# Running maximum over relations in the four-head relational layer, with the next layer's attention columns as row sums on VectorE

## Chip, cores and metric

The kernel runs on one core of one Trainium2 chip. It is one long program: seven graph layers with feed-forward parts between them, on 625 nodes of 768 features. The metric is its time on the device in microseconds, the median of several runs.

## The reference, cut to what matters

The change is in the last pair of graph layers, two relational attention layers with three relations each. The first has four heads of 192 columns (layer 5 of the kernel), the second one head of 768 (layer 6).

```python
def rgat_conv(x, W, q, k, b, src, dst, etype, heads, out_ch, n_nodes):
    xr = jnp.einsum('nd,rdf->rnf', x, W)          # one projection per relation
    oi, oj = xr[etype, dst], xr[etype, src]
    alpha = jax.nn.leaky_relu(oi @ q + oj @ k, 0.2)
    m = jax.ops.segment_max(alpha, dst, num_segments=n_nodes)
    e = jnp.exp(alpha - m[dst])
    z = jax.ops.segment_sum(e, dst, num_segments=n_nodes)
    a = e / (z[dst] + 1e-16)
    msg = (a[:, :, None] * oj.reshape(-1, heads, out_ch)).reshape(-1, heads * out_ch)
    return jax.ops.segment_sum(msg, dst, num_segments=n_nodes) + b
h = jax.nn.elu(rgat_conv(x, W1, q1, k1, b1, ...))   # layer 5: 4 heads
out = rgat_conv(h, W2, q2, k2, b2, ...)             # layer 6: 1 head
```

The softmax of a node runs over the edges of all three relations together: one maximum, one sum.

## The kernel before, in words

**How the work is cut.** The 625 nodes are T = 5 tiles of 125 rows, the 768 features K = 6 blocks of 128. The edges are dense 625 x 625 tables in DRAM, one for each relation: a `mask` (0 or a very negative number) and edge counts `ct`. Matrices of full precision are split into a high and a low part (`Wh`/`Wl`, `xTh`/`xTl`, `hl`/`Pl` for attention columns), and a product is three matmuls. Each engine runs its own list of instructions in the order in which the code is written (`gnn_pe` L1438, `gnn_act` L1474, `gnn_dve` L1523, `gnn_pool` L1576, and `gnn_sp` for the transfers); semaphores tie them together. TensorE writes to eight banks in a ring; `open_job` waits until the last reader of the next bank has let it go (`frees`). Weights come through a ring of four slots, `Wraw` (`load_raw`).

**Attention columns.** The scores of a relation are x·(W·k) and x·(W·q), so the columns W·k and W·q are folded from the weights first (`wq_pe`). For each of the 18 tiles (3 relations, 6 blocks) TensorE transposes the tile (`turn`, L788, six transposes), ScalarE copies it (`wq_act`), TensorE multiplies it with the attention vectors (`product`, L799), ScalarE takes the high part, and VectorE the low part from the same bank (`wq_dve`, L881), which frees the bank. Layer 5 does this ahead of everything else; the normalization of its input stands in `gnn_dve` behind the first three low parts. The fold of layer 6, by `early = {6: {(5, 0): (0, 1, 2)}}`, stands in layer 5's relation 0, behind its projection. Its columns go to `W1`, 2 for each tile, and layer 6 splits them (`wq_split_act`).

**Layer 5 before.** TensorE: fold, transposes of the normalized rows, column products of relations 0 and 1 (`col_pe`, two jobs for each relation), first job of relation 0's projection (`lin_pe`, L1124, ten jobs for a relation), score transposes (`acT_pe`), the column product of relation 2, the other projection jobs, layer 6's fold, limits (`turnrow_pe`, L1018), aggregation (`agg_pe`, L1316: 100 matmuls of 194 columns). Then twice limits, projection, aggregation. The scores of source nodes go from `col_pe`'s banks to `rows` (`col_act`), and from there GpSimd spreads a row over 128 partitions (`broadcast`, L1055) into one of four buffers. VectorE adds each to the mask and takes the maximum of each row (`max_dve`, L1078): 4 heads x 5 tiles for each relation, 60 in all, for which the mask tables of the three relations follow one another in one buffer. `na_dve` and `m_dve` (L1100 to L1111) make one maximum `mm` of all relations and from it the limits `Rc` of each relation; `spread_dve` (L1005, L1007) lays them out in a buffer that `wq_pe` also uses, so it waits for the last product; TensorE transposes them, ScalarE copies them to `rows` (`turnrow_act`, L1027), and GpSimd broadcasts two rows for each head.

**Probabilities.** For each of 20 (head, tile) pairs ScalarE makes two exponentials (`p_act_first`, L1237, L1242; the first to `n1_row`, a ring of four rows, two of which lie in the mask's buffer), VectorE takes the larger (L1270) and multiplies with the counts (L1286), and `agg_pe` reads the result. `agg_dve` copies the first relation's sums to `tok` and `dn` (denominator) and adds those of the later relations (L1373 to L1379). Beside them ScalarE and GpSimd split the next relation's weights (`split_act` L893, `split_pool` L911). `fin_dve` divides, L1399.

## Time and profile before

| | |
|---|---|
| runs | 2079.43, 2083.86 (median), 2088.44 us |
| profiled execution | 2071.51 us, span of the trace 2069.8 us |
| granted TensorE clock, mean | 0.869 |
| TensorE busy | 1675.5 us (81% of the span) |
| VectorE busy | 1259.2 us (61%) |
| ScalarE busy | 926.5 us (45%) |
| GpSimd busy | 391.9 us (19%) |

The shares are means over the whole program. Layer 5 is about 373 us of it, and its stages have different limits, so it is read by stretches: for each the busy time of every engine, the granted clock, and what the waiting engine waited for. Of a line in a timeline, the first two numbers are start and duration in us, and the bracket is the idle time before it and what ended that.

### The profile page before, as it was taken

How to read it: one execution, taken by the hardware profiler on the slowest of the kernel's cores; microseconds unless marked ns; L12 is line 12 of the kernel's file. 1: busy time of each engine (PE TensorE's matmuls, PEld its weight loads, DVE VectorE, ACT ScalarE, POOL GpSimd, SP SyncE). 2: the span in 40 equal slices, each digit the busy share in tenths (PEclk: the TensorE clock that was granted, in tenths of full speed). 3: DMA queues.
4: the chain of work that ended last, by engine and by line, in shares of the span. 5: the costliest groups of instructions: out<-in, count | busy, mean ns of one | idle time of the engine just before them, and what ended most of it. 6: DMA issues, size and time to landing. Idle time of an engine off the chain costs nothing. (4 is left out here: it accounts for less than half of the span.)

```text
span 2069.8 us, 27034 instructions
## 1 busy us (share of the span) xinstructions
PE 1675.5 (81%) x9648; PEld 1585.6 (77%) x9648; DVE 1259.2 (61%) x2452; ACT 926.5 (45%) x1614; POOL 391.9 (19%) x453
## 2 busy tenths in 40 slices
PE   7788668887499884999999297999877997779952
PEld 6787568886489784888888296999877997579951
DVE  6878627459852444788988625551738457443365
ACT  6687435325342322777777223234226544233301
POOL 0000032231113331111110212202204230242200
PEclk9999769798698985999999698988858998789985
DMA  3000120100101034899999401225140202111100
GB/s 87 1 16 1 50 95 1 50 23 16 54 16 57 5 91 182 304 373 365 370 380 342 119 1 35 62 79 158 36 133 22 55 16 59 54 49 47 50 1 37
DMA packets 94146, 201.40 MB, mean 97 GB/s; under 512 B 26932, under 2 KB 41450, under 8 KB 94014
## 3 DMA queue, kind: packets, MB, share of 16 engines
q1 hardware_dynamic: 85796, 180.84, 25.6%
q0 software_dynamic: 3808, 13.37, 2.9%
q10 hardware_dynamic: 4410, 5.47, 0.8%
q8 instruction: 78, 1.28, 0.3%
q14 instruction: 54, 0.44, 0.1%
...
## 5 line engine op out<-in xcount | busy, mean ns | idle before, releaser
L1124 PE MATMUL bank<-Wh,xTh 128*125 128x384 f32 x660 | 225.0, 341 | 1.6 <-DVE xTl L615 1.6
L1124 PE MATMUL bank<-Wh,xTl 128*125 128x384 f32 x660 | 223.6, 339 | 0.0
L1124 PE MATMUL bank<-Wl,xTh 128*125 128x384 f32 x660 | 223.5, 339 | 0.0
L326 PE MATMUL bank<-bc 125*125 125x313 bf16 (+1 forms) x1200 | 177.4, 310 | 40.9 <-DVE bc L371 28.4
L326 PEld LDWEIGHTS bank<-bc 125*125 125x125 bf16 x1200 | 166.4, 143 | 51.5 <-DVE bc L371 31.7
L1316 PE MATMUL bank<-h_full,P_full 125*125 125x194 f32 x1000 | 179.3, 341 | 32.5 <-DVE P_full L1286 11.3
L1316 PEld LDWEIGHTS bank<-h_full,P_full 125*125 125x125 f32 x1000 | 172.8, 196 | 39.1 <-issue 22.0
L1078 DVE CUSTOM_DVE_ANT_0 tmp<-mask,bc 125x625 f32<-125x625 bf16 x125 | 117.0, 936 | 102.8 <-POOL bc L1055 54.7
L911 POOL TENSOR_TENSOR Wl<-Wraw,Wh 128x768 fp32r<-128x768 f32 x66 | 126.5, 1940 | 197.4 <-ACT Wh L893 168.9
L1055 POOL PARTITION_BROADCAST bc<-rows x75 | 83.2, 1109 | 371.5 <-ACT rows L1027 118.7
L799 PEld LDWEIGHTS bank<-att,tmp 128*128 128x128 f32 x720 | 128.0, 276 | 10.3 <-ACT tmp L855 10.3
L799 PE MATMUL bank<-att,tmp 128*128 128x8 f32 (+1 forms) x720 | 125.7, 309 | 9.9 <-ACT tmp L855 9.9
L1124 PEld LDWEIGHTS bank<-Wh,xTh 128*125 128x125 f32 x660 | 123.3, 187 | 2.3 <-DVE xTl L615 1.9
L596 PE MATMUL bank<-ident,tok 125*128 125x125 f32 x300 | 57.7, 377 | 81.8 <-issue 67.3
L1124 PEld LDWEIGHTS bank<-Wl,xTh 128*125 128x125 f32 x660 | 123.3, 187 | 0.0
L1124 PEld LDWEIGHTS bank<-Wh,xTl 128*125 128x125 f32 x660 | 123.0, 186 | 0.0
L1270 DVE TENSOR_TENSOR tmp<-tmp 125x625 f32<-125x625 f32 x64 | 55.4, 866 | 109.1 <-ACT tmp L1242 109.1
L855 ACT ACTIVATE tmp<-bank 128x384 f32<-128x384 f32 x120 | 54.1, 494 | 146.9 <-PE bank L788 111.3
L596 PEld LDWEIGHTS bank<-ident,tok 125*128 125x128 f32 x300 | 54.5, 209 | 85.0 <-issue 78.7
L1332 PE MATMUL bank<-hh,Ph 125*125 125x386 f32 (+1 forms) x300 | 105.0, 350 | 16.1 <-DVE hl L1178 12.8
L788 PE MATMUL bank<-ident,Wraw 128*128 128x128 f32 x360 | 66.8, 349 | 56.9 <-DMA Wraw<-in_L_gnn_W_dram 36.7
L369 DVE TENSOR_SCALAR bc<-tmp,rows 125x625 bf16<-125x625 f16 x240 | 90.5, 388 | 28.8 <-PE bank L326 28.1
...
## 6 DMA issues: line engine op xcount, KB each, us to landing
...
```

The source lines that it names most:

```text
L326: m = pe.matmul(jobs[t][0:Q, 0:w], hot_d[:, g % RING, t * Q:(t + 1) * Q], hot_s[:, g % RING, 0:w], start=first, stop=g == g1)
L369: m = v.tensor_scalar(hot_d[:, g % RING, 0:N], iot16, e_dst[:, c], None, ALU.is_equal)
L596: m = pe.transpose(ps[:, j * Q:(j + 1) * Q], tok[:, t, k * 128:(k + 1) * 128], ident[0:Q, 0:Q])
L788: m = pe.transpose(ps[:, j * 128:(j + 1) * 128], raw((src, l.i, r, k))[:, 0, f * 128:(f + 1) * 128], ident[:, :])
L799: m = pe.matmul(ps[:, 400:400 + n2], wt_buf(l, r, k, b)[:, j * 128:(j + 1) * 128], att[:, l.att, f, 0:n2], start=f == 0, stop=f == K - 1)
L911: g.tensor_tensor(Wl[:, k * D:(k + 1) * D], raw(("w", l.i, r, k))[:, 0, :], Wh[:, k * D:(k + 1) * D].bitcast(F32), ALU.subtract).then_inc( ...
L1055: g.partition_broadcast(bc[:, (n % 4) * N:(n % 4 + 1) * N], rows[h32:h32 + 1, slot * N:(slot + 1) * N], 128).then_inc(*pool_event(bcg, key))
L1078: m = v.tensor_tensor_reduce(out=ttile(0)[0:Q, :], in0=mask[:, t, :], in1=brow(("as", l.i, r, h)), scale=1.0, scalar=-3e38, op0=ALU.add, o ...
L1124: m = pe.matmul(ps[0:Q, 0:HD], s_[:, k, t * Q:(t + 1) * Q], m_[:, k * D + hf * HD:k * D + (hf + 1) * HD], start=k == 0 and n == 0, stop=k ...
L1270: v.tensor_tensor(n1, n1, ttile(2 + s_par(l, r, h, s))[0:Q, :], ALU.max).then_inc(*pd.at((l.i, r, h, s)))
L1316: m = pe.matmul(banks[d][0:Q, 0:l.C + 2], prow(Pfull, s)[:, d * Q:(d + 1) * Q], hfull[0:Q, c:c + l.C + 2], start=s == 0, stop=s == T - 1)
L1332: m = pe.matmul(banks[d][0:Q, 0:w], prow(s_, s)[:, d * Q:(d + 1) * Q], m_[0:Q, c:c + w], start=s == 0 and n == 0, stop=s == T - 1 and n == 2)
```

## The change

**Layer 6's fold** leaves TensorE: `early` is empty for layer 6. A column W·k is a sum over each row of the tile times k, so `fold_dve` makes it on VectorE with one `tensor_tensor_reduce` of 128 x 768 (multiply, add, result in one column of `W1`), two for each tile. The tiles come through a second ring, four slots in `P_full`; k and q come broadcast into a plain view of a low-part buffer (`hl_f`). SyncE issues the 18 tiles between those of layer 5's own fold, two tiles behind. VectorE runs the two row sums of tile n ahead of layer 5's own low part of tile n - 2; the normalization stands behind tile 6.

**Layer 5 goes relation by relation**: projection of relation r, column product and score transposes of relation r + 1, limits of r, aggregation of r. VectorE does the maxima of relation r only, and `m_running_dve` makes the limits from the maximum over the relations up to r. When a later relation raises it, ScalarE makes the kept share exp(old maximum - new maximum) (`keep_act`), and `agg_dve` multiplies what was summed before with it while it adds. GpSimd's score broadcasts of relation r + 1 stand behind the weight splits of relation r. Two of the four `n1_row` buffers leave the mask's buffer, so that the mask of relation r + 1 can come during relation r.

On TensorE, at the end of relation 0's projection, before: the last tile of layer 6's fold (L788, L799), limits (L1018), aggregation (L1316), the limits of relation 1, its projection.

```order
L788 MATMUL bank<-ident,Wraw 128x128 x6
L799 MATMUL bank<-att,tmp 128x2 x18
L1018 MATMUL bank<-ident,tmp 97x125 x10
L1316 MATMUL bank<-h_full,P_full 125x194 x100
L1018 MATMUL bank<-ident,tmp 97x125 x10
L1124 MATMUL bank<-Wh,xTh 125x384
L1124 MATMUL bank<-Wl,xTh 125x384
```

The same place now (line numbers of the changed kernel), with the last matmuls of relation 1's column product (L988), its score transposes (L1024), relation 0's limits (L1076), the aggregation (L1411), and relation 1's projection (L1217).

```order
L988 MATMUL bank<-xTh,hl 98x312
L988 MATMUL bank<-xTl,hl 98x312
L988 MATMUL bank<-xTh,Pl 98x312
L1024 MATMUL bank<-ident,h_low_plain 125x98 x5
L1076 MATMUL bank<-ident,tmp 97x125 x10
L1411 MATMUL bank<-h_full,P_full 125x194 x100
L1217 MATMUL bank<-Wh,xTh 125x384
```

The fold's transposes and products are gone from here, the column product and score transposes of relation 1 have come, and the aggregation is followed by a projection in place of limits.

On VectorE, at layer 5's own fold, before: statistics of the input (L563 to L576), three low parts (L881), normalization (L581), the other low parts.

```order
L563 BN_STATS st<-x 125x6 x10
L567 BN_AGGR mv<-st 125x2 x5
L570 TENSOR_SCALAR sd<-mv 125x5
L881 TENSOR_TENSOR Pl<-bank,hl 128x4x2 x3
L576 RECIPROCAL rs<-sd 125x5
L581 TENSOR_SCALAR tok<-x,mv,rs 125x768 x5
L881 TENSOR_TENSOR Pl<-bank,hl 128x4x2 x15
```

Now, in the middle of the same fold: row sums (L818; the second row of each is the write of the summed column) and layer 5's low parts (L929).

```order
L818 ISA rows,W<-P_full,h_low_plain 128x768
L818 ISA W 128x1
L929 TENSOR_TENSOR Pl<-bank,hl 128x4x2
L818 ISA rows,W<-P_full,h_low_plain 128x768
L818 ISA W 128x1
```

Two row sums have come ahead of each low part; six stand ahead of the first.

On VectorE, behind the maxima, before: the steps of `na_dve` and `m_dve` for all three relations.

```order
L994 TENSOR_SCALAR na<-ac 125x20 x3
L1100 TENSOR_TENSOR mt<-Am,ac 125x20
L1103 SCALAR_TENSOR_TENSOR mm<-mt 125x20
L1100 TENSOR_TENSOR mt<-Am,ac 125x20
L1103 SCALAR_TENSOR_TENSOR Am<-mt 125x20
L1107 TENSOR_TENSOR mm<-mm,Am 125x20
L1100 TENSOR_TENSOR mt<-Am,ac 125x20
L1103 SCALAR_TENSOR_TENSOR Am<-mt 125x20
L1107 TENSOR_TENSOR mm<-mm,Am 125x20
L1110 TENSOR_TENSOR Rc<-mm,ac 125x20
L1111 SCALAR_TENSOR_TENSOR Rc<-ac,mm 125x20
```

Now, behind relation 0's maxima alone (the first row is the write of the last of them): `na_dve` (L1052), `m_running_dve` (L1182 to L1201), and the spread of its limits (L1063, L1065).

```order
L1138 ISA Am 125x1
L1052 TENSOR_SCALAR na<-ac 125x20
L1182 TENSOR_TENSOR mt<-Am,ac 125x20
L1184 SCALAR_TENSOR_TENSOR mt<-mt 125x20
L1188 COPY mm<-mt 125x20
L1196 TENSOR_SCALAR mt<-mm 125x20
L1198 TENSOR_TENSOR mt<-mt,mm 125x20
L1200 TENSOR_TENSOR Rc<-mt,ac 125x20
L1201 SCALAR_TENSOR_TENSOR Rc<-ac,mt 125x20
L1063 COPY tmp<-Rc 125x5x96
L1065 COPY tmp<-Rc 125x5
```

The steps of relations 1 and 2 have moved behind the maxima of their own relation, which stand behind the aggregation of the relation before.

The diff, cut to its core:

```diff
-                for r in range(l.R):
-                    load_q(l, r)
+            if l.i == 5:
+                fold_rows_sp(sp)
+                tiles = [(r, k) for r in range(l.R) for k in range(K)]
+                for n, (r, k) in enumerate(tiles):
+                    load_q(l, r, [k])
+                    if n >= 2:
+                        fold_tile_sp(sp, *tiles[n - 2])
+                for r, k in tiles[-2:]:
+                    fold_tile_sp(sp, r, k)
...
+                        if l.i == 5:
+                            for z, rz, k in q[4:]:
+                                load_q(z, rz, [k])
+                            load_mask(1)
+                        else:
+                            load_mask(1)
+                            load_mask(2)
                     elif l.i > 0 and l.att is not None:
                         load_mask(0)
                 else:
                     load_counts(r)
+                    if l.i == 5 and r + 1 < l.R:
+                        load_mask(r + 1)
...
-        early = {6: {(5, 0): (0, 1, 2)}}
+        early = {6: {}}
...
+        def fold_tile(r, k):
+            return Pfull[:, (r * K + k) % 4 * D:((r * K + k) % 4 + 1) * D]
+
+        def att_row(which):
+            return hl_f[:, 2304 + which * D:2304 + (which + 1) * D]
...
+        def fold_tile_sp(sp, r, k):
+            n = r * K + k
+            if n >= 4:
+                sp.wait_ge(*fold.after(((n - 4) // K, (n - 4) % K, 1)))
+            sp.dma_start(fold_tile(r, k), w_src(L[6], r, k)).then_inc(*row_in[n % 4].at((r, k), 16))
+
+        def fold_dve(v, r, k):
+            v.wait_ge(*row_in[(r * K + k) % 4].after((r, k)))
+            if r == 0 and k == 0:
+                v.wait_ge(*att_in.after("rows"))
+                v.wait_ge(*done.after(("f2", "logits")))
+            for which in range(2):
+                c = (r * K + k) * 2 + which
+                if c > 0:
+                    v.wait_ge(*fold.after(((c - 1) // 2 // K, (c - 1) // 2 % K, (c - 1) % 2)))
+                v.tensor_tensor_reduce(out=rows[:, 0:D], in0=fold_tile(r, k), in1=att_row(which), scale=1.0, scalar=0.0,
+                                       op0=ALU.mult, op1=ALU.add, accum_out=W1[:, c:c + 1]).then_inc(*fold.at((r, k, which)))
...
+        def score_rows(l, r):
+            if l.i == 5:
+                return hl_f[:, 2304:2304 + N]
+            return rows[:, (r % 2) * N:(r % 2 + 1) * N]
+
         def col_act(a, l, r):
-            m1, slot = col_width(l), r % 2
-            if r > 1:
+            m1 = col_width(l)
+            if l.i == 5 and r == 0:
+                a.wait_ge(*fold.after((REL - 1, K - 1, 1)))
+            if l.i == 5 and r > 0:
+                a.wait_ge(*bcg.after(("as", l.i, r - 1, l.H - 1)))
+                a.wait_ge(*done.after(("acT", l.i, r - 1)))
...
+                    if l.i == 5 and r > 0:
+                        v.wait_ge(*pl.after((l.i, r - 1, l.H - 1, T - 1)))
...
+        def m_running_dve(v, l, r):
+            H = l.H
+            score_d = ac[:, r, :, H:2 * H]
+            v.wait_ge(*agv.after((l.i, "A", r, H - 1, T - 1)))
+            v.tensor_tensor(mt[:, :, 0:H], Am[:, r, :, 0:H], score_d, ALU.add).then_inc(*agv.at((l.i, "q", r)))
+            v.wait_ge(*agv.after((l.i, "q", r)))
+            v.scalar_tensor_tensor(mt[:, :, 0:H], mt[:, :, 0:H], SLOPE, mt[:, :, 0:H], ALU.mult, ALU.max).then_inc(
+                *agv.at((l.i, "l", r)))
+            v.wait_ge(*agv.after((l.i, "l", r)))
+            if r == 0:
+                v.tensor_copy(mm[:, :, 0:H], mt[:, :, 0:H]).then_inc(*agv.at((l.i, "m", r)))
+            else:
+                v.tensor_tensor(Am[:, r, :, 0:H], mm[:, :, 0:H], mt[:, :, 0:H], ALU.max).then_inc(*agv.at((l.i, "new", r)))
+                v.wait_ge(*agv.after((l.i, "new", r)))
+                v.tensor_tensor(keep[:, r, :, 0:H], mm[:, :, 0:H], Am[:, r, :, 0:H], ALU.subtract).then_inc(*scale_in.at(r))
+                v.wait_ge(*scale_in.after(r))
+                v.tensor_copy(mm[:, :, 0:H], Am[:, r, :, 0:H]).then_inc(*agv.at((l.i, "m", r)))
+            v.wait_ge(*agv.after((l.i, "m", r)))
+            v.tensor_scalar(mt[:, :, 0:H], mm[:, :, 0:H], NEG / 100, -NEG, ALU.is_lt, ALU.mult).then_inc(*agv.at((l.i, "no edge", r)))
+            v.wait_ge(*agv.after((l.i, "no edge", r)))
+            v.tensor_tensor(mt[:, :, 0:H], mt[:, :, 0:H], mm[:, :, 0:H], ALU.add).then_inc(*agv.at((l.i, "limit", r)))
+            v.wait_ge(*agv.after((l.i, "limit", r)))
+            v.tensor_tensor(Rc[:, r, 0, :, 0:H], mt[:, :, 0:H], score_d, ALU.subtract)
+            v.scalar_tensor_tensor(Rc[:, r, 1, :, 0:H], score_d, -SLOPE, mt[:, :, 0:H], ALU.mult, ALU.add).then_inc(
+                *agv.at((l.i, "R", r)))
+
+        def keep_act(a, r):
+            a.wait_ge(*scale_in.after(r))
+            a.activation(keep[:, r, :, :], keep[:, r, :, :], ACT.Exp).then_inc(*scale_out.at(r))
...
+            if l.i == 5 and i >= 2:
+                return (hl_f[0:Q, 2304 + N:2304 + 2 * N], Pl_f[0:Q, 2304:2304 + N])[i - 2]
...
+                        if l.i == 5:
+                            part_kept = keep[:, r, d, part:part + 1]
+                            v.wait_ge(*scale_out.after(r))
+                            v.scalar_tensor_tensor(dn[:, d, den:den + 1], dn[:, d, den:den + 1], part_kept, ps[0:Q, w:w + 1],
+                                                   ALU.mult, ALU.add)
+                            v.scalar_tensor_tensor(tok[:, d, c0:c0 + w], tok[:, d, c0:c0 + w], part_kept, ps[0:Q, 0:w],
+                                                   ALU.mult, ALU.add).then_inc(*frees(key, agr, (l.i, r, d, part)))
+                            continue
...
-                    if r < 2:
+                    if r < (1 if l.i == 5 else 2):
                         col_pe(pe, l, r)
             for r in range(l.R):
                 jobs = [(t, hf) for t in range(T) for hf in range(2)]
+                if l.i == 5:
+                    lin_pe(pe, l, r, jobs[:1])
+                    if r == 0:
+                        acT_pe(pe, l, 0)
+                    lin_pe(pe, l, r, jobs[1:])
+                    if r + 1 < l.R:
+                        col_pe(pe, l, r + 1)
+                        acT_pe(pe, l, r + 1)
+                    for z, rz in early_at(l, r):
+                        wq_pe(pe, z, rz)
+                    for w in range(2):
+                        turnrow_pe(pe, ("R", w, l.i, r), Rc[:, r, w, :, :], w, l, agv.after((l.i, "R", r)))
+                    agg_pe(pe, l, r)
+                    continue
...
+                if l.i == 5:
+                    ahead = 2 * T
+                    for t, hf in jobs:
+                        lin_act(a, l, r, t, hf)
+                        if r == 0 and (t, hf) == (0, 0):
+                            acT_act(a, l, 0)
+                    if r + 1 < l.R:
+                        col_act(a, l, r + 1)
+                        acT_act(a, l, r + 1)
...
+            if l.i == 5:
+                tiles = [(r, k) for r in range(l.R) for k in range(K)]
+                for n in range(len(tiles) + 2):
+                    if n < len(tiles):
+                        fold_dve(v, *tiles[n])
+                    if n > 1:
+                        wq_dve(v, l, tiles[n - 2][0], [tiles[n - 2][1]])
+                    if n == K:
+                        norm_apply_dve(v, l.turn, turn_norm[l.turn][1])
+            elif l.att is not None:
                 wq_dve(v, l, 0, range(K // 2))
-            if l.turn in turn_norm:
+            if l.i != 5 and l.turn in turn_norm:
                 norm_apply_dve(v, l.turn, turn_norm[l.turn][1])
...
             for r in range(l.R):
+                if l.i == 5:
+                    max_dve(v, l, r)
+                    na_dve(v, l, r)
+                    m_running_dve(v, l, r)
...
                         split_pool(g, l, r + 1, next_weights(l, r, h * T + s))
                 for n in (T, T + 1):
                     if l.H == 1:
                         split_pool(g, l, r + 1, next_weights(l, r, n))
+                if l.i == 5 and r + 1 < l.R:
+                    scores(r + 1)
```

## Rows read from the trace of the kernel before

**Rows 1.** Table by stretches of layer 5: length, busy us (instructions), granted clock, DMA share.
```profile
core 0: us, PE busy (x) PEld busy (x) DVE busy (x) ACT busy (x) POOL busy (x), PEclk, DMA share, GB/s
1371.80:1423.60 51.80, 49.86 (x326) 49.60 (x324) 13.30 (x44) 20.58 (x55) 1.44 (x40) 0.71 0.51 150
1430.60:1441.10 10.50, 10.46 (x73) 10.46 (x74) 0.00 (x0) 4.74 (x8) 10.46 (x6) 1.00 0.62 153
1441.10:1479.80 38.70, 38.57 (x233) 38.24 (x233) 20.95 (x45) 6.81 (x24) 9.38 (x9) 1.00 0.14 51
1479.80:1550.40 70.60, 52.97 (x326) 52.86 (x324) 35.52 (x96) 18.22 (x55) 4.30 (x4) 0.62 0.38 112
1550.40:1561.40 11.00, 2.40 (x11) 2.10 (x11) 2.80 (x6) 7.55 (x12) 3.63 (x4) 0.50 0.00 0
1561.40:1602.40 41.00, 36.87 (x200) 35.80 (x200) 38.90 (x75) 28.38 (x40) 17.32 (x10) 0.92 0.07 22
1602.40:1604.50 2.10, 1.05 (x10) 1.04 (x10) 1.38 (x7) 0.36 (x1) 0.00 (x0) 1.00 0.65 178
1604.50:1636.90 32.40, 31.82 (x184) 31.50 (x182) 7.65 (x9) 12.74 (x25) 5.82 (x6) 1.00 0.23 60
1636.90:1675.80 38.90, 35.24 (x200) 34.39 (x200) 34.73 (x69) 25.89 (x36) 19.06 (x8) 0.96 0.08 23
1675.80:1710.20 34.40, 32.82 (x190) 32.53 (x190) 8.97 (x16) 13.16 (x25) 5.81 (x6) 1.00 0.06 21
1710.20:1744.70 34.50, 33.57 (x200) 32.71 (x200) 28.74 (x69) 21.65 (x30) 2.61 (x2) 1.00 0.05 15
```

**Rows 2.** Timeline of VectorE, 1448 to 1550: start, us, operation [idle before <-releaser].
```profile
1448.79 0.81 DVE L1078 CUSTOM_DVE_ANT_0 tmp<-mask,bc 125x625 f32<-125x625 bf16 x1 [18.20 <-POOL bc L1055]
...
1468.22 0.81 DVE L1078 CUSTOM_DVE_ANT_0 tmp<-mask,bc 125x625 f32<-125x625 bf16 x1
...
1527.10 0.18 DVE L1103 SCALAR_TENSOR_TENSOR mm<-mt 125x20 f32<-125x20 f32 x1
...
1549.71 0.46 DVE L1005 COPY tmp<-Rc 125x480 f32<-125x480 f32 x1 [20.49 <-PE bank L799]
```

**Rows 3.** Timeline of GpSimd behind the fold.
```profile
1430.63 10.88 POOL L911 TENSOR_TENSOR Wl<-Wraw,Wh 128x768 fp32r<-128x768 f32 x6 [57.05 <-ACT Wh L893]
1447.81 0.95 POOL L1055 PARTITION_BROADCAST bc<-rows  x1 [6.30 <-issue]
```

**Rows 4.** Timeline of ScalarE ahead of relation 0's exponentials.
```profile
1555.34 1.28 ACT L1237 ACT_TABLE_LOAD   x1 [2.13 <-issue]
```

**Rows 5.** Groups of VectorE by line and shape, 1370 to 2070: busy us, mean ns.
```profile
L1379 DVE TENSOR_TENSOR tok<-tok,bank 125x192 f32<-125x192 f32 x40 | 13.4, 349 | 0.0
...
L1399 DVE SCALAR_TENSOR_TENSOR tok<-tok,rd,bb 125x192 f32<-125x192 f32 x20 | 6.7, 410 | 0.0
```

**Rows 6.** Timeline of GpSimd behind relation 0's aggregation.
```profile
1611.39 0.95 POOL L1055 PARTITION_BROADCAST bc<-rows  x1 [9.60 <-issue]
```

**Rows 7.** Timeline of VectorE: first low parts, and row sums of the last stage.
```profile
1379.25 0.23 DVE L881 TENSOR_TENSOR Pl<-bank,hl 128x8 fp32r<-128x8 f32 x2
...
2012.77 0.96 DVE L2532 CUSTOM_DVE_ANT_0 Wraw<-tok 125x768 f32<-125x768 f32 x1 [0.17 <-DVE tok L581]
...
2013.77 0.96 DVE L2532 CUSTOM_DVE_ANT_0 Wraw<-tok 125x768 f32<-125x768 f32 x1
```

**Rows 8.** Timeline of TensorE in the fold: transposes (L788), products (L799) of a tile.
```profile
1379.46 0.55 PE L788 MATMUL bank<-ident,Wraw 128*128 128x128 f32 x3 [1.94 <-DVE Pl L881]
...
1395.53 0.85 PE L788 MATMUL bank<-ident,Wraw 128*128 128x128 f32 x6
1396.22 1.40 PE L799 MATMUL bank<-att,tmp 128*128 128x8 f32 x12
...
1411.03 1.52 PE L788 MATMUL bank<-ident,Wraw 128*128 128x128 f32 x6
1412.34 2.57 PE L799 MATMUL bank<-att,tmp 128*128 128x8 f32 x12
```

68 lines of the change are left out of this document (41 added, 27 removed).

## Prediction

> **What bounds the kernel now.** I read the table by stretches first, because the change touches one piece of a long program: the four-head relational layer (layer 5), which runs from 1371.8 to 1744.7 us of a 2069.8 us span [rows 1]. The stretches of layer 5 are, in order: fold of its own attention columns (51.8 us), transposes of the normalized rows (1423.6 to 1430.6), column products, scores and relation 0's projection (10.5 and 38.7), then 70.6 us in which TensorE folds the attention columns of the *next* layer, then limits and wait (11.0), aggregation of relation 0 (41.0), and twice limits, projection and aggregation (2.1 + 32.4 + 38.9 and 34.4 + 34.5). The reader should see two things. In the 70.6 us stretch TensorE is busy for 52.97 us only, at a granted clock of 0.62, and no other engine is busy for more than 35.52. And in each projection of a later relation VectorE is busy for 8 to 9 us of some 32: there is room beside it.
>
> Then I read who waits at the end of the 70.6 us stretch. VectorE wrote the limits of all relations and sat idle for 20.49 us before it could spread them at 1549.71 [rows 2], waiting for TensorE's fold. So the limits were ready at about 1529.2. It is TensorE's fold that ends this stretch; without it the maxima of three relations would end it, 21 us earlier.
>
> **The change, part by part.** I count from X, the end of layer 5's own fold (before: 1423.6), and against the profiled execution.
>
> *1. The early fold leaves TensorE.* The 70.6 us go [rows 1]. Since only relation 0's maximum is now needed before its limits, the other wait (for 1529.2) goes too. What is late next: relation 0's first projection job needs the low halves of the weights, which GpSimd finishes at 1430.63 + 10.88 = X + 17.9 [rows 3], as before. TensorE reaches that job at X + 7.0 (transposes) + 5.25 (one column product, half of the 10.5 in [rows 1]) = X + 12.2 and waits for 5.7 us. One job of the projection costs 3.2 us (32.4 over 10), so nine more and the end of the first give X + 47.2, the score transposes 0.7, the column product of relation 1 5.25, its copy and transposes 1.5: X + 54.7. Is VectorE ready? GpSimd's first broadcast came at 1447.81 after 6.30 us of idle time [rows 3], the twenty maxima took 1448.79 to 1469.0, and eight small steps of 0.2 us [rows 2] with the spread make some 3 us: X + 48.4, earlier than TensorE. Limits and the wait for the first tile 11.0, aggregation 41.0 [rows 1]: X + 106.7, against 1602.4 - 1423.6 = 178.8 before. **Saved: 72.1 us.**
>
> *2. Relations 1 and 2 lose their overlap.* Before, limits stood first, and exponentials ran beside the projection. Now a projection comes first (31.8 without its last wait), then for relation 1 also the column product 5.25 and 1.5 for copy and transposes, and only then limits, and a bare wait for rows, broadcasts, exponentials and the first tile. That wait is the 11.0 of relation 0, less 1.3 for the table load, which the kept share's exponential has already caused [rows 4], and less 1.1, since the transposes take half as long at the full clock: 8.6. The aggregation loses its head start (41.0 against 38.9: 2.1), and the rescaling turns additions of 349 ns into scalar-tensor-tensor instructions of 410 [rows 5], 20 of them 1.2 us, with as many small ones 1.5. Relation 1: 31.8 + 5.25 + 1.5 + 8.6 + 38.9 + 2.1 + 1.5 = 89.7 against 73.4. Relation 2: 31.8 + 8.6 + 34.5 + 3.6 = 78.5 against 68.9. **Cost: 16.3 + 9.6 = 25.9 us.**
>
> What hides the maximum itself: after an aggregation GpSimd needs up to 9.60 us before its first broadcast (the idle time behind its last weight split [rows 6]) and 1 us for it, VectorE 16.2 (twenty times 0.81) to 20.3 (as in relation 0, beside more broadcasts) for the maxima [rows 2], 3 for steps and spread: 30 to 34 us, beside 38.5 of TensorE's work in relation 1 and 31.8 in relation 2. I take it as hidden in both; relation 2 may be short by 2 us.
>
> *3. Row sums on VectorE.* 18 tiles, two row sums each. The nearest row is the same instruction on 768 columns: 0.96 us, 1.00 from start to start [rows 7]. 36 of them are 36.0 us. VectorE is busy for only 13.30 us of that stretch [rows 1], and some 6 of these, low parts and normalization, come behind 1379.3: it needs 42.3 us from there, so 1421.6, just short of X. Most of it is covered, therefore. Two things are not. First, TensorE reuses a bank only when VectorE has written a low part, and the first low part now stands behind six row sums: 1379.25 [rows 7] becomes about 1385.4, and TensorE's wait for it, 1.94 us before [rows 8], grows by **6 us**. Secondly, SyncE's queue alternates the tiles of both weights. A row-sum tile stands behind a tile that waits for TensorE's transposes, and where TensorE ends a relation, with products only, the row sums wait too. Bounds: below, none of it shows (0, VectorE done at 1421.6); above, all that is left after 1385.5 runs at the lower clock, where a tile takes 1.52 + 2.57 less an overlap of 0.24 = 3.85 us against 0.85 + 1.40 less 0.30 = 1.95 at the full clock [rows 8]: 62 us, so X + 24. The stretch before was a mixture (granted 0.71). I take +9: the 6 us, and 3 for the queue, nearer to the low end, as the granted 0.71 is a mean and not the lower level. GpSimd is idle there (1.44 us), so nothing contends with VectorE. The first four tiles and the two broadcast rows load during the previous stage and cost nothing.
>
> *4. The rest*: the other maximum steps are 0.2 us each in the chain above; the separate buffers for exponentials remove no wait that shows, because mask loads came under the fold anyway. Layer 6 keeps its chain; its mask load comes earlier, at no gain, since it waits for the counts behind it. Nothing.
>
> **Sum**: -72.1 + 25.9 + 9 = -37.2 us. The profiled execution took 2071.51 us, which would become 2034. The median of the runs is 2083.86, 0.6% more than it, and takes the same difference: **2047 us**.
>
> **The rivals.**
>
> *The fold stage becomes the new bound.* For it: the clock granted to TensorE's fold is already 0.71 in the mean, its transposes and products doubled their time in parts of it [rows 8], and it was 0.50 wherever TensorE paused for long, as from 1550.4 to 1561.4 [rows 1]. Every 4 tiles there is a loop of load, row sums, low part, transposes. Against: VectorE's sum alone fits, and so do the transfers: 14 more tiles of 0.39 MB there are 5.5 MB beside the 7.8 (150 GB/s by 51.8 us), which would bring a DMA share of 0.51 [rows 1] to about 0.75 over 60 us. Price: X + 24 in place of + 9: 2062 us.
>
> *The limits of relations 1 and 2 show.* If GpSimd pauses like that twice (9.60 and again 9.60) or the scores come late, the chain is 40 to 44 us, 3.5 over in relation 1 and 10 in relation 2 at the middle: 2060 us. Against: the row shows one pause behind a split, none between broadcasts.
>
> *The clock in the aggregations (slower).* Before each of the three aggregations TensorE now waits for 7 to 9 us; before, only for the first. In that one the granted clock was 0.50 in the wait and 0.92 in the mean over the aggregation [rows 1]. If it stayed at the lower of its two levels, 1.2 instead of 2.4 GHz, the 36.87 busy us would be 67.8, some 27 us more for each, 80 in all: 2127 us. It makes the kernel slower from about half of that. Against it: the clock did come back under matmuls of 194 columns, in the very row that has the wait. The Trainium skill, "TensorE: Matmul & The Clock Gate", section "HAM oscillation — how this bites in real kernels", speaks for it: an idle wait in each step of a loop brings the clock down again in each step. By that rule, taken to its end, this rival's time would hold; the trace agrees with the fall and not with the staying.
>
> *It doesn't do what it says*: the gain of part 1 rests on relation 0's limits coming by X + 54.7. If its maximum still ended at 1529.2, only 21 us would be saved instead of 72 and, with the costs, the kernel would be slower by 14 (2098 us). The order shows one maximum ahead of the limits, so this has next to no chance.
>
> **How the numbers follow.** Forecast (2026 to 2056): 0.60. Fold stage (2056 to 2072): 0.20. Limits show: 0.08. Clock: 0.07. Not doing what it says, or no change: 0.05. The range: at the low end the fold costs nothing (-9), the aggregations are as before (-7), and the runs spread by 4.5; at the high end the fold takes + 24 (+15) and the limits show too (+13): **2026 to 2075**. Half a per cent, about what a measurement here can tell from no change, is 10 us. Faster: 0.60 + 0.20 + 0.08 = 0.88; slower, the clock and half of the last, with a little off the clock for its milder half: 0.08; within: 0.04.
>
> **What would show it.** In the changed profile, the 70.6 us stretch must be gone, and the first aggregation must begin some 65 us behind the end of the fold. TensorE's wait for VectorE's low part should grow from 1.9 to about 8 us, and the fold stage to about 61. Aggregations should begin 8 to 9 us behind the last column product, at a granted clock above 0.9 in their mean. A row sum of more than 1.0 us, a fold stage over 76 us, limits ready later than the projections, or a clock of 0.5 through an aggregation would make the forecast wrong.

## The result, and the profile after

The changed kernel takes **2051.39 us** (median of four, 2046.13 to 2056.76), the kernel before 2086.15 in the same comparison: ratio 0.9838, 95% interval 0.9807 to 0.9868. That is 34.8 us less, where 37.2 were forecast, and 2051 lies 4 us from the predicted 2047. Faster, by 1.6%.

One thing must be known to read the traces. Executions of one kernel differ by 10 us and more. The trace of before on which the prediction rests was of an execution of 2071.51 us, below the four runs timed beside it (2079 to 2091) and below all but two of the 43 in all comparisons (2069 to 2101); the first trace of the changed kernel is of its longest (2056.76). These two differ by 15 us only. So both kernels were traced a second time (`before_again`, `both_again`). In the views PE is TensorE, PEld its weight loads, DVE VectorE, ACT ScalarE and POOL GpSimd.

The table by stretches of the changed kernel's first trace (length, busy us and instructions, granted clock, DMA share, GB/s), for the rows of [rows 1]: own fold; turn and first column product; projection of relation 0 with the column product and score transposes of relation 1; limits and wait; aggregation; then the same for relations 1 and 2 (the last projection with its wait).

```profile
core 0: us, PE busy (x) PEld busy (x) DVE busy (x) ACT busy (x) POOL busy (x), PEclk, DMA share, GB/s
1374.60:1442.60 68.00, 59.88 (x326) 59.41 (x324) 46.99 (x116) 21.24 (x55) 1.44 (x40) 0.58 0.58 193
1442.60:1455.10 12.50, 11.06 (x68) 10.83 (x69) 5.32 (x11) 7.62 (x15) 2.67 (x2) 0.81 0.62 151
1455.10:1501.40 46.30, 41.81 (x227) 39.74 (x226) 19.85 (x52) 9.06 (x21) 12.73 (x9) 0.93 0.27 71
1501.40:1511.50 10.10, 1.28 (x12) 1.09 (x12) 2.48 (x4) 7.71 (x16) 3.63 (x4) 0.69 0.06 25
1511.50:1555.90 44.40, 37.49 (x202) 36.69 (x203) 40.62 (x75) 28.43 (x40) 17.29 (x10) 0.92 0.08 24
1555.90:1593.80 37.90, 37.29 (x222) 37.02 (x221) 20.65 (x57) 5.80 (x12) 4.66 (x4) 1.00 0.28 77
1593.80:1602.60 8.80, 1.21 (x12) 1.00 (x11) 2.61 (x4) 6.48 (x16) 3.64 (x4) 0.71 0.00 1
1602.60:1650.60 48.00, 39.32 (x201) 38.53 (x202) 41.72 (x73) 28.45 (x40) 18.98 (x13) 0.88 0.09 31
1650.60:1690.90 40.30, 32.60 (x190) 32.39 (x190) 22.53 (x63) 11.02 (x22) 4.79 (x6) 0.94 0.07 24
1690.90:1730.50 39.60, 36.51 (x200) 35.42 (x200) 35.69 (x73) 24.46 (x34) 5.70 (x4) 0.93 0.06 18
```

The 70.6 us stretch is gone, and relation 0's aggregation begins 68.9 us behind the fold's end (65.7 forecast). But the fold is 68.0 us long (51.8 before), at a granted clock of 0.58, and the aggregations are 44.4, 48.0 and 39.6 (41.0, 38.9 and 34.5 before).

The same view of the second traces: fold and three aggregations, first of the kernel before, then of the changed one.

```profile
1369.30:1424.80 55.50, 53.56 (x327) 53.29 (x325) 13.30 (x44) 20.78 (x55) 1.44 (x40) 0.66 0.36 116
1567.60:1612.20 44.60, 37.28 (x200) 36.19 (x200) 40.81 (x75) 28.39 (x40) 17.16 (x10) 0.92 0.09 25
1646.70:1690.50 43.80, 35.42 (x200) 34.35 (x200) 36.37 (x69) 25.89 (x36) 18.34 (x8) 0.96 0.09 30
1725.00:1759.40 34.40, 33.54 (x200) 32.70 (x200) 28.68 (x69) 21.62 (x30) 2.60 (x2) 1.00 0.05 15
```

```profile
1371.40:1436.60 65.20, 56.96 (x326) 56.20 (x324) 47.00 (x116) 21.11 (x55) 1.44 (x40) 0.60 0.58 199
1506.00:1550.70 44.70, 37.54 (x202) 36.74 (x203) 40.91 (x75) 28.43 (x40) 16.77 (x10) 0.92 0.08 25
1597.40:1642.20 44.80, 37.83 (x201) 37.03 (x202) 41.49 (x73) 28.45 (x40) 16.76 (x10) 0.91 0.08 25
1682.60:1722.20 39.60, 36.26 (x200) 35.14 (x200) 35.69 (x73) 24.40 (x34) 5.70 (x4) 0.94 0.06 19
```

The kernel before has longer aggregations here (44.6 and 43.8) than in [rows 1] and a longer fold (55.5). What the change does, stage by stage, in us; a relation is counted from the end of the stage ahead to the end of its aggregation:

| | forecast | first traces | second traces |
|---|---|---|---|
| own fold | +9 | 68.0 - 51.8 = +16.2 | 65.2 - 55.5 = +9.7 |
| relation 0 | -72.1 | 113.3 - 178.8 = -65.5 | 114.1 - 187.4 = -73.3 |
| relation 1 | +16.3 | 94.7 - 73.4 = +21.3 | 91.5 - 78.3 = +13.2 |
| relation 2 | +9.6 | 79.9 - 68.9 = +11.0 | 80.0 - 68.9 = +11.1 |
| sum | -37.2 | -17.0 | -39.3 |

Spans: 2069.8 to 2055.0 (-14.8) and 2083.8 to 2046.1 (-37.7). They differ from the sums mostly because layer 5 begins 2.8 and 2.1 us later in the changed kernel's traces. The second pair is nearer to the medians.

### The profile page after: what moved, and what is told of

Read it like the earlier page. It is cut to its first block and busy times, and to the rows that moved or that the text cites. A ratio compares the mean times of both kernels' runs of the same rounds, so it can differ in the third digit from the quotient of the medians.

```text
span 2055.0 us, 26356 instructions
## 1 busy us (share of the span) xinstructions
PE 1643.5 (80%) x9324; PEld 1549.8 (75%) x9324; DVE 1301.1 (63%) x2535; ACT 911.3 (44%) x1562; POOL 387.6 (19%) x453
## 5 line engine op out<-in xcount | busy, mean ns | idle before, releaser
L1411 PE MATMUL bank<-h_full,P_full 125*125 125x194 f32 x1000 | 186.8, 350 | 56.9 <-DVE P_full L1381 26.9
L1217 PE MATMUL bank<-Wh,xTh 128*125 128x384 f32 x660 | 226.3, 343 | 5.8 <-POOL Wl L959 3.9
L1411 PEld LDWEIGHTS bank<-h_full,P_full 125*125 125x125 f32 x1000 | 179.8, 203 | 63.6 <-issue 36.9
L1217 PE MATMUL bank<-Wl,xTh 128*125 128x384 f32 x660 | 223.8, 339 | 0.0
L1217 PE MATMUL bank<-Wh,xTl 128*125 128x384 f32 x660 | 223.8, 339 | 0.0
L1217 PEld LDWEIGHTS bank<-Wh,xTh 128*125 128x125 f32 x660 | 123.5, 187 | 8.3 <-POOL Wl L959 5.7
L1113 POOL PARTITION_BROADCAST bc<-rows x63 | 68.4, 1085 | 319.3 <-ACT rows L1085 156.1
L1217 PEld LDWEIGHTS bank<-Wl,xTh 128*125 128x125 f32 x660 | 123.6, 187 | 0.0
L1217 PEld LDWEIGHTS bank<-Wh,xTl 128*125 128x125 f32 x660 | 123.3, 187 | 0.0
L1335 ACT ACTIVATE tmp<-bc,na 125x625 f32<-125x625 f32 x125 | 100.9, 807 | 17.5 <-DVE tmp L1365 8.6
L847 PEld LDWEIGHTS bank<-att,tmp 128*128 128x128 f32 x504 | 98.4, 300 | 10.3 <-ACT tmp L903 10.3
L847 PE MATMUL bank<-att,tmp 128*128 128x8 f32 (+1 forms) x504 | 96.2, 328 | 9.9 <-ACT tmp L903 9.9
L1427 PE MATMUL bank<-hl,Ph 125*125 125x386 f32 (+1 forms) x300 | 103.2, 344 | 0.0
```

Of the source, the lines that this page charges most:

```text
L847: m = pe.matmul(ps[:, 400:400 + n2], wt_buf(l, r, k, b)[:, j * 128:(j + 1) * 128], att[:, l.att, f, 0:n2], start=f == 0, stop=f == K - 1)
L1113: g.partition_broadcast(bc[:, (n % 4) * N:(n % 4 + 1) * N], src[h32:h32 + 1, :], 128).then_inc(*pool_event(bcg, key))
L1217: m = pe.matmul(ps[0:Q, 0:HD], s_[:, k, t * Q:(t + 1) * Q], m_[:, k * D + hf * HD:k * D + (hf + 1) * HD], start=k == 0 and n == 0, stop=k ...
L1335: flat_ = a.activation(ttile(2 + s_par(l, r, h, s))[0:Q, :], brow(("R2", l.i, r, h)), ACT.Exp, bias=na[:, r, s, h:h + 1], scale=-1.0)
L1411: m = pe.matmul(banks[d][0:Q, 0:l.C + 2], prow(Pfull, s)[:, d * Q:(d + 1) * Q], hfull[0:Q, c:c + l.C + 2], start=s == 0, stop=s == T - 1)
L1427: m = pe.matmul(banks[d][0:Q, 0:w], prow(s_, s)[:, d * Q:(d + 1) * Q], m_[0:Q, c:c + w], start=s == 0 and n == 0, stop=s == T - 1 and n == 2)
```

## The experiments

**The change again.** No edit.

> The changed kernel unchanged, a second time, beside the runs below. Time 2051 us, within 8. The first trace of it has 68.0 us in layer 5's own fold (51.8 before), 65.5 us less from the fold's end to the end of relation 0's aggregation, 21.3 more in relation 1 and 10.7 more in relation 2: together 17 us less, where the medians differ by 35. Theory: the fold stage is where executions differ, because its matmuls ran at the lower clock almost throughout in this execution; in a second trace it should be shorter than 68, by up to 16 us, and the other three numbers should come back within 2 us. Rival: the stages are the same in every execution, and the traced execution of the kernel before was an unusually short one: fold stage 66 to 70 again.

2053.93 us (2047.86 to 2054.93), ratio 0.9876 (0.9828 to 0.9925). The fold is 65.2 us, 2.8 shorter: within the theory's wide span and 0.8 below the rival's, so it decides little between them. Relation 1 came back 3.2 us shorter, so not within 2; relations 0 and 2 did.

**The kernel before again.** No edit.

> The kernel before, unchanged, for a second trace. The first traced execution took 2071.5 us, less than the lowest of its runs (2079.4), and its fold stage 51.8 us; the kernel with the running maximum alone has the same fold stage and took 61.2 in it, at the lower clock. Theory (the first trace was a lucky one): 2080 to 2092 us, with 58 to 62 us in layer 5's fold stage or as much more in layer 6's fold (70.6). Rival (the stages are the same in every execution): fold stage 51 to 53, layer 6's fold 70 to 71, and the difference lies outside layer 5.

2085.52 us, one run. The time is as the theory said; the fold stage, 55.5, lies between both guesses, and layer 6's fold is as long as in [rows 1]. The longer time is in the fold stage (+3.7), in relation 0 between the two folds (+5.4, where TensorE now waits for GpSimd's low halves) and in the aggregations of relations 0 and 1 (+3.6, +4.9): part of both theories was wrong.

**One part alone: row sums.** Against the kernel before:

```diff
-        early = {6: {(5, 0): (0, 1, 2)}}
+        early = {6: {}}
...
+                        fold_dve(v, *tiles[n])
```

> The kernel before with layer 6's fold as row sums on VectorE, and the maxima of all three relations ahead of the first limits as before. By the prediction's first part, the limits then end relation 0's wait, at 105.6 us behind the fold's end (1529.2 in the trace of before) in place of 126: 21 us less, up to 30 if the masks come sooner, and 9 to 16 more in the fold stage; nothing changes in relations 1 and 2. Time 2065 to 2081 us. Rival (the row sums bring the whole gain): 2047 to 2055 us.

2074.04 us, ratio 0.9962 (0.9935 to 0.9989); as expected. TensorE now waits for the three maxima (timeline of TensorE, ahead of the limits):

```profile
1544.70 1.54 PE L1060 MATMUL bank<-ident,tmp 125*97 125x125 f32 x6 [48.62 <-DVE tmp L1049]
```

Its fold ended at 1437.1, so the limits come 107.6 us behind it, where [rows 2] gave 105.6. Some 20 of the 48.6 us are loads: VectorE, on its way through the maxima, waited for the mask tables of relations 1 and 2 (timeline of VectorE). How much earlier masks alone would have brought was not run.

```profile
1493.93 0.81 DVE L1120 CUSTOM_DVE_ANT_0 tmp<-mask,bc 125x625 f32<-125x625 bf16 x1 [8.72 <-DMA mask<-mask_by_type]
...
1524.27 0.81 DVE L1120 CUSTOM_DVE_ANT_0 tmp<-mask,bc 125x625 f32<-125x625 bf16 x1 [11.43 <-DMA mask<-mask_by_type]
```

**The other part alone: running maximum.** Against the changed kernel, as all that follow:

```diff
-        early = {6: {}}
+        early = {6: {(5, 0): (0, 1, 2)}}
...
-                        fold_dve(v, *tiles[n])
```

> The changed kernel with layer 6's fold back on TensorE, behind relation 0's projection and ahead of its limits, and the running maximum kept. By the prediction, relation 0's limits are then ready early but stand behind the fold: relation 0 is as long as before, less the 16.8 us for which that fold waited for the mask loads; relations 1 and 2 cost 26 (predicted) to 32 (first trace) more. Time 2092 to 2118 us, slower than before. Rival (the running maximum brings the gain by itself): under 2070 us.

2093.98 us, ratio 1.0065 (1.0029 to 1.0102): slower, as expected. Table by stretches, layer 5's own fold and layer 6's:

```profile
1371.60:1432.90 61.30, 59.37 (x325) 59.13 (x324) 13.22 (x44) 21.19 (x55) 1.44 (x40) 0.59 0.42 127
1488.60:1546.90 58.30, 58.30 (x326) 58.23 (x325) 0.00 (x0) 17.99 (x57) 0.00 (x0) 0.59 0.44 136
```

Layer 6's fold no longer waits for masks (58.3 us, TensorE busy all along), but it stands in the path. By the medians of these runs and of the kernel before beside them (2081.33), the parts are worth -7.3 and +12.6 us alone and -27.4 together: each takes away one of two things that ended the same wait, so **the gain needs both**. Row sums alone bring a quarter of it, the running maximum alone costs time. Note the own fold: 61.3 us here without a row sum, 51.8 and 55.5 in the kernel before with the same instructions.

**Low parts ahead of row sums.**

```diff
-                    if n < len(tiles):
-                        fold_dve(v, *tiles[n])
-                    if n > 1:
-                        wq_dve(v, l, tiles[n - 2][0], [tiles[n - 2][1]])
+                    if n < len(tiles):
+                        wq_dve(v, l, tiles[n][0], [tiles[n][1]])
+                    if n > 0:
+                        fold_dve(v, *tiles[n - 1])
```

> The changed kernel with the low part of tile n ahead of the row sums of tile n - 1 on VectorE, so that no low part stands behind six row sums. Theory (order and clock): TensorE's wait for the first low part goes from 8.1 us back to 2 to 3, its clock does not fall there, and the fold stage is 52 to 58 us in place of 68: 2036 to 2043 us. Rival (loads): the row-sum tiles share SyncE's queue and the transfers, VectorE's waits for them (2.9, 2.3, 5.0 and 1.4 us in the first trace) set the length, and the stage stays at 64 to 70: 2049 to 2053 us.

2053.77 us, ratio 0.9863 (0.9803 to 0.9923), beside 0.9876 of the change: no gain. TensorE's first wait fell to 1.73 us and the fold to 60.4, longer than the theory's 52 to 58, since the clock was low all the same (0.60 granted; table by stretches):

```profile
1370.00:1430.40 60.40, 58.07 (x326) 57.45 (x324) 43.20 (x108) 20.89 (x55) 1.44 (x40) 0.60 0.60 204
```

And the 4.8 us were given back: aggregation 0 began 1.2 us earlier (1504.8 against 1506.0), because the next things were late (TensorE waited 0.99 and 3.09 us for VectorE's part of the turn, and GpSimd's low halves began only 0.8 us earlier), and it was 47.1 us long, against 44.7.

**Only the first four row-sum tiles loaded.** The row sums run as before, but 14 of the 18 tiles are left out of the loads, and the first four are read again in their place.

```diff
-                    if n >= 2:
+                    if 2 <= n < 6:
                         fold_tile_sp(sp, *tiles[n - 2])
...
-            v.wait_ge(*row_in[(r * K + k) % 4].after((r, k)))
+            v.wait_ge(*row_in[(r * K + k) % 4].after((0, (r * K + k) % 4)))
```

> The changed kernel with only the first four row-sum tiles loaded; the other 28 row sums read these four again (14 of layer 6's 18 column pairs are left wrong). The fold stage was 65 to 68 us with the change and 61.2 in the kernel that has no row sums but the same order otherwise. Theory (order): the 4 to 7 us come from the low parts behind row sums, TensorE's wait of 8.1 us stays, and the stage stays at 63 to 67. Rival (loads): without 14 transfers in SyncE's queue the stage is 59 to 62. In either case the weights of relation 0 arrive sooner, and TensorE's three waits of 1 us for their low halves should go.

One run, 2047.19 us. TensorE's first wait stayed (8.10 us). The fold was 61.6 us, which is the rival's figure, but the difference lies in TensorE's busy time (53.5 us against 57 to 60, granted clock 0.63), and that varies as much between executions of one kernel (49.9 and 53.6 before). Whether the transfers cost anything is left open. TensorE's waits for low halves stayed too: a miss of both.

**Row sums behind the turn.** Six tiles in the fold, twelve behind it.

```diff
...
+                    if n > 0 and n % 3 == 0:
+                        fold_dve(v, *tiles[n // 3 - 1])
...
             turn_dve(v, l.turn, xT_free[l.turn])
+            if l.i == 5:
+                for n in range(6, 18):
+                    fold_dve(v, *tiles[n])
```

> The changed kernel with 6 of the 18 tiles' row sums in the fold stage, each behind a low part, and 12 behind the turn, where VectorE waited 20 us for the first scores; their loads stand behind relation 0's weights, and the attention rows lie in two other places, so that no copy waits for the row sums. With the low parts alone ahead, the fold's end came 6 us earlier, but relation 0's limits only 1.2, as turn, weights and their low halves were late. Theory (weights are late next): with the weights ahead of 12 tiles the gain stays, 5 to 10 us against the changed kernel: ratio to the kernel before 0.982 to 0.985, 2044 to 2049 us. Rival (GpSimd's low halves are slowed by the row sums beside them, or the maxima come late): no gain, 0.987, 2052 to 2056 us.

2049.23 us, ratio 0.9840 (0.9778 to 0.9902): at the edge of the theory. The fold is 52.3 us (table by stretches), but VectorE waits for the first moved tile (timeline of VectorE), and relation 0's limits come 5.8 us late.

```profile
1371.20:1423.50 52.30, 50.59 (x326) 50.17 (x324) 22.39 (x64) 20.58 (x55) 1.44 (x40) 0.68 0.57 180
```

```profile
1438.76 1.63 DVE L819 CUSTOM_DVE_ANT_0 rows<-P_full,P_low_plain 128x768 f32<-128x768 f32 x1 [8.18 <-DMA P_full<-in_L_gnn_W_dram]
```

**Low halves left out.** GpSimd's subtractions for the weights of relations 1 and 2 are made one column wide in place of 768.

```diff
+                wide = 1 if l.i == 5 and r > 0 else D
-                g.tensor_tensor(Wl[:, k * D:(k + 1) * D], raw(("w", l.i, r, k))[:, 0, :],
+                g.tensor_tensor(Wl[:, k * D:k * D + wide], raw(("w", l.i, r, k))[:, 0, 0:wide],
```

> The changed kernel with the low halves of relation 1's and 2's weights made one column wide on GpSimd in place of 768 (the rest of them is left out). The aggregations of relations 0 and 1 take 44.4 to 48.0 us with the change, where the prediction put 41.0; in them single VectorE instructions take 1.4 to 2.4 us in place of 0.80, at the times of GpSimd's low halves. Theory (the two engines disturb each other): without them both aggregations are 37 to 40 us, as relation 2's (39.3), which has none: 10 to 14 us less, 2038 to 2044 us. Rival (the lost head start of the exponentials and the rescaling make the aggregation long): 43 to 46 us each, 2050 to 2055 us.

2037.85 us, ratio 0.9776 (0.9713 to 0.9839). Aggregations 39.4 and 40.3 us (table by stretches), where the theory said 37 to 40 and the rival 43 to 46:

```profile
1504.50:1543.90 39.40, 35.62 (x202) 34.80 (x203) 34.07 (x75) 28.25 (x40) 9.10 (x13) 0.95 0.10 33
1590.60:1630.90 40.30, 36.93 (x202) 36.13 (x203) 35.84 (x73) 28.45 (x40) 10.54 (x13) 0.92 0.10 32
```

In `both_again` the place is seen in the timelines of GpSimd and VectorE:

```profile
1537.12 8.86 POOL L959 TENSOR_TENSOR Wl<-Wraw,Wh 128x768 fp32r<-128x768 f32 x4 [7.34 <-issue]
```

```profile
1535.78 0.81 DVE L1381 SCALAR_TENSOR_TENSOR P_full<-tmp,ct 125x625 f32<-125x625 f32 x1
...
1537.22 2.41 DVE L1381 SCALAR_TENSOR_TENSOR P_full<-tmp,ct 125x625 f32<-125x625 f32 x1
...
1541.91 2.40 DVE L1381 SCALAR_TENSOR_TENSOR P_full<-h_low_plain,ct 125x625 f32<-125x625 f32 x1
1544.24 2.41 DVE L1381 SCALAR_TENSOR_TENSOR P_full<-P_low_plain,ct 125x625 f32<-125x625 f32 x1
```

The reader should see the same instruction at 0.81 us ahead of GpSimd's four low halves and at 2.40 beside them, three times. The Trainium skill, "SBUF — State Buffer", section "SBUF: two separate sides", says that an instruction of VectorE with two inputs in SBUF and one of GpSimd that reads SBUF lock each other out for a whole instruction; the trace agrees in that both grow (0.81 to 2.40 us, and a low half from 1.8, 10.88 over 6 in [rows 3], to 2.2, 8.86 over 4).

The kernel before has the same stretch, so the change did not bring it. In the trace of [rows 1], relation 0's aggregation (timelines of GpSimd and VectorE):

```profile
1572.07 4.40 POOL L911 TENSOR_TENSOR Wl<-Wraw,Wh 128x768 fp32r<-128x768 f32 x2 [6.64 <-ACT Wh L893]
```

```profile
1574.72 2.42 DVE L1286 SCALAR_TENSOR_TENSOR P_full<-tmp,ct 125x625 f32<-125x625 f32 x1
```

**Limits ahead of the column product**, and then **exponentials ahead of the score copies**.

```diff
-                    lin_pe(pe, l, r, jobs[1:])
+                    n = (10, 8, 8)[r]
+                    lin_pe(pe, l, r, jobs[1:n])
+                    for w in range(2):
+                        turnrow_pe(pe, ("R", w, l.i, r), Rc[:, r, w, :, :], w, l, agv.after((l.i, "R", r)))
+                    lin_pe(pe, l, r, jobs[n:])
...
```

> The changed kernel with TensorE's transposes of the limits moved ahead: in relation 0 behind the projection, ahead of relation 1's column product; in relations 1 and 2 behind the eighth of ten projection jobs; ScalarE's copies likewise. The limits are written 10.5 us (relation 0) and 13 us (relation 1) before TensorE reaches them, and TensorE then stands for 8.8, 7.6 and 7.7 us until the first probabilities. Theory (the bare wait of the prediction's second part is an order, not a need): the waits fall to 1 to 3 us, 15 to 24 us less in all, 2030 to 2039 us. Rival (VectorE's and ScalarE's chain in the aggregation sets the end, and it waits for something else than the limits): under 5 us, 2048 to 2053 us.

2047.87 us, ratio 0.9835 (0.9774 to 0.9895): the time is the rival's. The waits fell only to 6.5, 5.0 and 5.1 us. The timeline of ScalarE says why in relation 0: the exponentials stand behind the copies of relation 1's scores (L1015, L1035), which wait for TensorE.

```profile
1498.13 0.43 ACT L1015 ACTIVATE h_low_plain<-bank 98x311 f32<-98x311 f32 x1 [2.06 <-PE bank L988]
1499.50 0.18 ACT L1035 ACTIVATE ac<-bank 125x15 f32<-125x15 f32 x1 [0.94 <-PE bank L1024]
...
1499.91 1.28 ACT L1330 ACT_TABLE_LOAD   x1
1501.21 0.82 ACT L1330 ACTIVATE tmp<-bc,ac 125x625 f32<-125x625 f32 x1
```

```diff
...
+                    for e in range(2):
+                        p_act_first(a, l, r, 0, e)
                     if r + 1 < l.R:
                         col_act(a, l, r + 1)
...
```

> The kernel limits_first, and on ScalarE the exponentials of the first two tiles of each relation moved ahead of the copies of relation r + 1's scores. With the limits alone moved, TensorE still waited 6.5, 5.0 and 5.1 us for the first probabilities: the limits had been broadcast in time, but the exponentials stood behind those copies (first one at 1501.93, the broadcasts done by 1497.9). Theory (ScalarE's order holds the rest): the waits fall to 1 to 4 us, and VectorE gets ahead of TensorE in the aggregation: 2028 to 2042 us, 10 to 20 less than the changed kernel beside it would take. Rival (VectorE with GpSimd's low halves beside it sets the aggregation's end, whenever it begins): 2045 to 2050 us, as limits_first.

2039.86 us, ratio 0.9790 (0.9761 to 0.9820), in the theory's range. Relation 0's aggregation starts without a wait (timeline of TensorE), at 1498.2:

```profile
1498.23 2.15 PE L1411 MATMUL bank<-h_full,P_full 125*125 125x194 f32 x8 [0.25 <-DVE P_full L1381]
```

Relation 1's wait fell to 1.9 us. Relation 2's stayed at 5.1, outside the theory's 1 to 4: no scores are copied there, and its first exponential still stands behind the projection's last copy.

**All three**, with 12 tiles in the fold and 6 behind the turn; its core, against `low_first`, beside the edits of `limits_exps`:

```diff
-                    if n > 0:
-                        fold_dve(v, *tiles[n - 1])
+                    if n > 0 and n % 3 > 0:
+                        fold_dve(v, *tiles[n // 3 * 2 + n % 3 - 1])
```

> The kernel limits_exps with the row sums of 12 tiles in the fold stage, each behind a low part, and those of 6 tiles behind the turn, with their loads behind relation 0's weights. With 12 tiles behind the turn, the fold stage was 52 us in place of 65 to 68, but relation 0's limits came 5.8 us late, as VectorE waited 8.2 us for the first of these tiles. Theory: with 6 tiles there both gains stay: fold stage 52 to 60 us, limits not late, 8 to 14 us less than limits_exps: 2018 to 2032 us. Rival (the fold stage's clock alone decides its length, and it falls back to 60 to 65): 2030 to 2040 us.

2027.41 us, ratio 0.9721 (0.9687 to 0.9755), as expected: fold 58.6 us. But the aggregations took 48.4 and 56.5 us in the trace (table by stretches), which is of the longest of the four executions, 2040.85 us.

```profile
1371.20:1429.80 58.60, 56.67 (x326) 56.43 (x324) 33.75 (x88) 20.99 (x55) 1.44 (x40) 0.61 0.60 195
1491.80:1540.20 48.40, 40.39 (x202) 39.09 (x203) 40.87 (x75) 30.38 (x46) 18.26 (x10) 0.86 0.10 30
1579.10:1635.60 56.50, 38.60 (x203) 36.37 (x203) 40.59 (x73) 30.57 (x46) 24.66 (x13) 0.88 0.08 24
```

An early start alone does not make them long: in `limits_exps` they took 45.0 and 44.6 us. In the longer one a low half of GpSimd's lasted as long as VectorE's work beside it (timelines of GpSimd and VectorE):

```profile
1592.84 10.80 POOL L960 TENSOR_TENSOR Wl<-Wraw,Wh 128x768 fp32r<-128x768 f32 x2 [7.32 <-issue]
```

```profile
1594.69 0.80 DVE L1364 TENSOR_TENSOR tmp<-tmp 125x625 f32<-125x625 f32 x1
...
1601.17 0.80 DVE L1380 SCALAR_TENSOR_TENSOR P_full<-tmp,ct 125x625 f32<-125x625 f32 x1
...
1614.08 0.81 DVE L1364 TENSOR_TENSOR P_low_plain<-P_low_plain,tmp 125x625 f32<-125x625 f32 x1 [8.41 <-ACT tmp L1334]
```

Of GpSimd's two low halves the first took 1.81 us, the second 8.91. It lay beside ten VectorE instructions that followed each other without a gap, each with two inputs in SBUF and none slowed, and ended 1.7 us behind the last of them, about what a low half takes by itself. That VectorE held it up fits the rows, and no other run tests it. GpSimd's next broadcasts of limits stand behind it, ScalarE waited 10.37 us for those, and VectorE 8.41 for ScalarE.

Then the low halves on VectorE, against `all_three`:

```diff
+                    if n > 0 and l.i == 5:
+                        split_dve(v, l, r + 1, next_weights(l, r, n - 1))
```

> The kernel all_three with the low halves of relation 1's and 2's weights (six subtractions of 128 x 768 for each) moved from GpSimd to VectorE, at the same places of the aggregation. In all_three the aggregations of relations 0 and 1 take 48.3 and 56.5 us, in the kernel with these low halves left out 39.4 and 40.3. Theory (GpSimd's and VectorE's work disturb each other, and the broadcasts of heads 2 and 3 stand behind the low halves on GpSimd): 5 to 6 us of VectorE's time are added, and 14 to 20 taken away: 42 to 46 us each, 2005 to 2018 us. Rival (VectorE is full in the aggregation, and whatever is added to it is paid in full, or it waits there for ScalarE's high halves): 47 to 52 us each, 2022 to 2030 us.

2022.64 us, ratio 0.9697 (0.9643 to 0.9750). The same view:

```profile
1495.90:1542.80 46.90, 40.32 (x201) 38.68 (x202) 39.27 (x81) 30.70 (x45) 14.24 (x8) 0.86 0.11 39
1581.80:1628.90 47.10, 36.19 (x203) 34.47 (x202) 41.10 (x79) 30.91 (x46) 14.24 (x8) 0.96 0.09 27
```

46.9 and 47.1 us: less than 48.4 and 56.5, not the 42 to 46 expected, and the time is the rival's. This trace too is of the longest of four executions (2033.19), and the medians of the two kernels lie 5 us apart, so the step from 56.5 to 47.1 is not what the edit is worth. The twelve subtractions take 0.94 us each on VectorE, and none of its 125 x 625 instructions takes 2 us any more. The two last kernels' intervals overlap; both beat the changed kernel.

## Why the prediction was right, point by point

*Relation 0* (-72.1): right in size and reason: -65.5 and -73.3. The relation's maximum was ready early: its limits were spread by 1490.9, and TensorE reached them at 1501.5, 58.9 us behind the fold's end (54.7 forecast; GpSimd ended its low halves at 20.6 in place of 17.9). In `rows_only`, in which the limits stayed late, relation 0 took 164.9 us, 13.9 and 22.5 less than in the two traces of before (178.8, 187.4), the 21 of the last rival: the forecast needed both parts, as the text had it.

*Relations 1 and 2* (+16.3, +9.6): measured +13.2 to +21.3 and +11. Limits and the wait for the first tile took 8.8 and 9.0 us, forecast 8.6. The maxima were hidden in both: the limits lay ready 13 and 10 us before TensorE came. **Mis-sized:** the aggregations, in two ways.

- *"The aggregation loses its head start"* was put at 2.1 us, the difference of two lengths in one execution. In the timelines 31 of VectorE's 40 instructions of 125 x 625 fell inside the aggregations of relations 1 and 2 before, and 36 do now: five of 0.81 us, so 4.1 us. In relation 2, with no low halves beside it, this and the 1.5 us put down for the rescaling are about the 5.1 us by which it grew (34.5 to 39.6). The two were not separated by a run.
- *The length of an aggregation* was taken from one execution. Relation 0's took 41.0 and 44.6 us before and 44.4 and 44.7 after: by the second traces, the 3.4 us between the first are a difference of executions and no cost of the change. GpSimd's low halves are part of the length in both kernels. In the aggregations of relations 0 and 1, what VectorE's 125 x 625 instructions took above 0.81 us each adds up to 6.0 and 5.7 us in the first trace of before, 7.8 and 7.4 in the second, and to 6.8 to 7.9 in the changed kernel. The kernel before was not run without its low halves.

*Fold stage* (+9): +16.2 and +9.7, between the forecast and the rival's +24; the stage was expected at about 61 us and took 68.0 and 65.2. The first half of the term was exact: TensorE's wait grew from 1.94 [rows 8] to 8.12 us (timeline of TensorE), 6.2 in place of 6.

```profile
1388.38 0.90 PE L836 MATMUL bank<-ident,Wraw 128*128 128x128 f32 x3 [8.12 <-DVE Pl L929]
```

So was the row sum (groups of VectorE by line, 36 in all, 0.96 us each and 0.08 for the write of the sum):

```profile
L818 DVE CUSTOM_DVE_ANT_0 rows<-P_full,h_low_plain 128x768 f32<-128x768 f32 x36 | 34.5, 958 | 13.0 <-DMA P_full<-in_L_gnn_W_dram 11.6
...
L818 DVE DVE_READ_ACCUMULATOR2_ANT W<- 128x1 f32 x36 | 3.0, 82 | 0.0
```

The second half, 3 us for SyncE's queue, had the wrong cause. VectorE did wait for the tiles, 11.6 us in all by the row above, but its last row sum ended at 1438.2, ahead of the fold's end at 1442.6, and TensorE waited only that once. So the stage is TensorE's busy time plus that wait, and the busy time was 57.0 to 60.0 us in the six traces with the change's order and loads, against 49.9, 53.6 and 59.4 without row sums; the granted clock goes with it, 0.58 to 0.60 against 0.71, 0.66 and 0.59. The working took 51.8 us, the shortest of these stages, as the stage's length. What brings the clock down is not settled: `low_first` took the long wait away and had 0.60, and `spread_rows` had 0.68 with the same first wait.

*The clock in the aggregations* (the slower rival): no. Granted 0.92, 0.88 and 0.93; TensorE's busy time grew by 0.6, 4.1 and 2.9 us over [rows 1], not by 27. The Trainium skill, "TensorE: Matmul & The Clock Gate", section "HAM oscillation — how this bites in real kernels", lets an idle wait bring the clock down in each step; the trace shows the fall (0.69 in the stretch with the wait) and then the return (0.92 in the aggregation).

*Limits of relations 1 and 2, and a change that does nothing*: no. GpSimd paused once, for 7.0 and 6.2 us, ahead of the score broadcasts.

*Luck.* That the total lies 4 us from the forecast is partly luck. The two pairs of traces give -14.8 and -37.7 us for the same change, and the 3 us added for the queue were met by a longer busy time of TensorE, for which the sum had no term. What the runs bear out is the reason, that both waits must go, and the sizes of relation 0 and of TensorE's first wait.
